# Wo stage of a transformer layer: the sums of blocks of x move from GpSimd to VectorE

**Profiler page.** The page is one execution under the profiler, slowest core; times in us unless marked ns, Lnnn a source line. Parts: engine busy times, 40 slices in busy tenths (PEclk is TensorE's granted clock), DMA queues, the critical chain, the costliest instruction groups (busy, mean ns, idle before and its releaser), DMA issues. The chain is left out here.

```text
span 2330.7 us, 48181 instructions
## 1 busy us (share of the span) xinstructions
PE 2266.7 (97%) x20405; PEld 1245.2 (53%) x20405; DVE 1360.0 (58%) x2080; ACT 848.6 (36%) x1371; POOL 629.2 (27%) x486
## 2 busy tenths in 40 slices
PE   6999999999999999999999999999999999999998
PEld 4555567777777764444444444444444444444443
DVE  7654676676776634778666666666666687000101
ACT  3211056777777672334332323323233322000000
POOL 1533222222222221332433323333333200100010
PEclk9999999999999999999999999999999999999999
DMA  4424032212111103223232232332322497514111
GB/s 172 150 98 104 30 117 56 47 39 56 38 49 47 39 22 100 73 91 102 61 91 75 62 82 58 88 80 56 82 64 68 124 247 203 195 37 136 36 37 37
DMA packets 119128, 195.01 MB, mean 84 GB/s; under 512 B 16256, under 2 KB 83584, under 8 KB 115840
## 3 DMA queue, kind: packets, MB, share of 16 engines
q1 hardware_dynamic: 118912, 191.91, 29.0%
HBM read 141.30 MB, written 50.05 MB: 82 GB/s over the span
## 5 line engine op out<-in xcount | busy, mean ns | idle before, releaser
L168 DVE TENSOR_REDUCE mpart<-b_m 128x4 f32<-128x512 f32 x528 | 327.9, 685 | 161.3 <-PE b_m L155 161.3
L1355 PE MATMUL d_ps<-region,d_wc 128*128 128x512 f16 x1848 | 403.0, 380 | 8.0 <-ACT wos L1491 5.4
L1355 PE MATMUL d_ps<-region,held 128*128 128x512 f16 (+1 forms) x1848 | 382.6, 379 | 0.0
L885 ACT ACTIVATE region<-b_st,k_score 128x512 f32<-128x512 f32 x576 | 349.3, 696 | 88.8 <-PE b_st L827 88.1
L1355 PEld LDWEIGHTS d_ps<-region,d_wc 128*128 128x128 f16 x1848 | 181.1, 98 | 227.7 <-issue 11.8
L1355 PEld LDWEIGHTS d_ps<-region,held 128*128 128x128 f16 (+1 forms) x1848 | 173.8, 99 | 207.0 <-issue 0.4
L848 PE MATMUL av<-region,held 128*32 128x128 f32 x4608 | 233.7, 275 | 0.0
L848 PE MATMUL av<-region,ones 128*32 128x128 f32 x4608 | 231.4, 273 | 0.0
L1739 DVE BATCH_NORM_STATS2 d_o_st<-d_ps 128x6 f32<-128x512 f32 x32 | 20.8, 690 | 312.4 <-PE d_ps L1390 312.4
L991 POOL TENSOR_SCALAR_AFFINE_SELECT region<-region 128x512 f32<-128x512 f32 x128 | 80.4, 635 | 401.9 <-ACT region L885 401.9
L1382 PE MATMUL d_ps<-region,wos 128*128 128x512 f16 x816 | 181.9, 383 | 3.8 <-DMA held<-h_rows 3.8
(11 more groups left out here) (227 smaller groups left out, 3120.3 us busy)
## 6 DMA issues: line engine op xcount, KB each, us to landing
early<-q_rows SPq DMA_DIRECT2D x48, 256.0 KB, 4.2
h_rows<-d_xin SPq DMA_DIRECT2D x42, 256.0 KB, 2.6
h_rows<-d_x SPq DMA_DIRECT2D x42, 256.0 KB, 3.0
wos<-in_gu_sz SPq DMA_DIRECT2D x40, 256.0 KB, 6.8
d_zn<-in_gu_sz SPq DMA_DIRECT2D x40, 256.0 KB, 6.8
early<-in_x SPq DMA_DIRECT2D x16, 512.0 KB, 5.7
q_rows<-wos SPq DMA_DIRECT2D x64, 128.0 KB
d_xin<-in_x SPq DMA_DIRECT2D x16, 512.0 KB, 3.9
```

The source lines that it names most:

```text
L168: nc.vector.tensor_reduce(K.mpart[:, :, l, s - base(l)], bank.rearrange("p (h c) -> p h c", h=GQ), AX.X, ALU.max)\
L885: nc.scalar.activation(p32[:, G % RING, :], ST[G % ST_RING][:], ACT.Exp, scale=K.k_score[:, place_of(u)[1] // 2:place_of(u)[1] // 2 + 1]). ...
L1355: last = nc.tensor.matmul(bank(e, j)[p:p + w, :], wc[c % 2][:, j, a, k, 0:w], K.X[:, 4 * b:4 * b + 4, FACTOR[j], x, k, :], start=(j in OPE ...
```

**Starting point.**

- time, median of 3: 2333.04 us (2330.95 to 2334.55)
- profiled execution: 2332.4 us, span 2330.7 us
- TensorE (PE) busy: 2266.7 us, 97%
- VectorE (DVE) busy: 1360.0 us, 58%
- ScalarE (ACT) busy: 848.6 us, 36%
- GpSimd (POOL) busy: 629.2 us, 27%
- matmuls of the Wo stage (L1401): from 882.8 to 1073.4 us of the span

**Reference program.**

```python
x = x + _layernorm(attn(_layernorm(x), Wq, Wk, Wv, Wo))        # 32 heads, 8 KV heads, RoPE, causal
x = x + _layernorm(ffn(_layernorm(x), gate, up, down))
# attn: ... return out @ Wo.T
# ffn:
Wg, Wu, Wd = (dequantize(q, scale, zero) for ...)
g = jnp.einsum('bsh,ih->bsi', x, Wg)
u = jnp.einsum('bsh,ih->bsi', x, Wu)
h = jax.nn.silu(g) * u
return jnp.einsum('bsi,hi->bsh', h, Wd)
```

**Patch.** All five sums of each pair are formed on VectorE, as those of the last pair were before, right behind the scale and bias of an odd tile's first normalisation. Both parts of the low halves stand behind the second normalisation. ScalarE's first part of the high halves moves behind its normalisation, the second part behind the second deviation. GpSimd keeps only the `combine` calls there.

```diff
@@ scalar, x_high
-                if p < UT - 1:
-                    act.wait_ge(sum_ok, 5 * p + 2 + 3 * part)
-                else:
-                    act.wait_ge(dsum_ok, 2 + 3 * part)
+                act.wait_ge(sum_ok, 5 * p + 2 + 3 * part)
@@ scalar, tile loop
                 complete = i > 1 and i % 2 == 1
-                if complete:
-                    x_high(i // 2 - 1, 0)
                 spread(i)
                 normalise(i)
                 if complete:
-                    x_high(i // 2 - 1, 1)
+                    x_high(i // 2 - 1, 0)
                 if i == NT - 1:
                     keep_m2(0)
                 deviation(i)
+                if complete:
+                    x_high(i // 2 - 1, 1)
@@ vector
-            def x_sums():
-
-                dve.wait_ge(zt_out, NT)
+            def x_sums(p):
+
+                dve.wait_ge(zt_out, 2 * p + 2)
                 for to, a, b, op in SUMS:
-                    nc.vector.tensor_tensor(sums[:, to, :], sums[:, a, :], sums[:, b, :], op).then_inc(dsum_ok, 1)
+                    nc.vector.tensor_tensor(sums[:, to, :], sums[:, a, :], sums[:, b, :], op).then_inc(sum_ok, 1)
@@ vector, tile loop, behind nb of the first normalisation
                 if i > 1 and i % 2 == 1:
-                    x_low(i // 2 - 1)
+                    x_sums(i // 2 - 1)
@@ vector, tile loop, behind zn
                 if i > 1 and i % 2 == 1:
+                    x_low(i // 2 - 1)
                     x_low(i // 2 - 1, 1)
@@ vector, behind the tiles
-            x_sums()
+            x_sums(UT - 1)
@@ gpsimd
-            def x_sums(p):
-                pool.wait_ge(zt_out, 2 * p + 2)
-                for to, a, b, op in SUMS:
-                    nc.gpsimd.tensor_tensor(sums[:, to, :], sums[:, a, :], sums[:, b, :], op).then_inc(sum_ok, 1)
-
-            for p in range(UT - 1):
-                x_sums(p)
-                if p < 2:
-                    for q in ((0, 1), (2, 3, 4))[p]:
-                        combine(0, q)
+            for q in range(5):
+                combine(0, q)
```

More of the change, by code:

```diff
@@ L1081, in phase_tail @@
         nb_ok, std2_ok, rs2_ok = sem("nb_ok"), sem("std2_ok"), sem("rs2_ok")
-        zt_mm, zt_out, sum_ok, dsum_ok = sem("zt_mm"), sem("zt_out"), sem("sum_ok"), sem("dsum_ok")
+        zt_mm, zt_out, sum_ok = sem("zt_mm"), sem("zt_out"), sem("sum_ok")
         x_hi, x_lo = sem("x_hi"), sem("x_lo")
```

**Forecast.** It took VectorE's in-order chain of a tile pair to bound the Wo stage. Gains of 1.3 us (tile 5), 0.5 (tile 7) and 4 to 5 times 0.15 made about 2.5 us: 2330.8 us, range 2326.5 to 2335.5.

**Effect.** About level: a run takes 0.22% less time than it did.

2328.16 us median against 2333.48 us, 14 runs each: ratio 0.9978, 95% interval 0.9970 to 0.9986, so 3 to 7 us faster. The profiled execution took 2328.57 us with a span of 2326.9 us. The first line of this page is that of the busy times, with shares of the span and numbers of instructions.

What follows compares the result with a forecast made beforehand.

Steps and rivals of the forecast that it cites:

- VectorE sets the pace, TensorE's waits are its shadow: Wo stage: TensorE waits 5.46 us at tile 7 and 1.14 us at tile 14, so VectorE's in-order chain sets the end.
- TensorE would hand back at tile 14 what it wins in the middle: Early output of odd tiles shortens TensorE's 5.46 us wait, but it gives the win back at tile 14, waiting for VectorE.
- The account of an ordinary odd tile: VectorE, ordinary odd tile: about 3.1 us of added sums against savings of about 2.0 and 1.05 us; 0.1 to 0.2 us left.
- two savings: VectorE, odd tile: reciprocal wait of 2.25 us shrinks about 2.0 us; residual add without GpSimd beside it, 2.28 to 1.23 us.
- The sum of 2.5 us: Whole gain: 1.3 us at tile 5, 0.5 at tile 7, 4 to 5 other odd tiles at 0.15 us each.
- 1.3 forecast: Tile 5: gain of 1.3 us, as its reciprocal had waited 3.46 us, 1.2 us more, since GpSimd came late to the sums.
- That GpSimd costs VectorE time: Odd tiles: the residual add took 2.28 us beside GpSimd and 1.23 us undisturbed, so moving the sums saves 1.05 us.

**Why the prediction was right: its mechanism held, its sum left out the tile that gained most.**

The main cause: GpSimd's sums slowed VectorE's instructions beside them, and VectorE's in-order chain sets the end of the stage. From the statistics of tile 2 to the first difference of products behind the last tile, that chain fell from 172.07 to 167.26 us, by 4.8 us, and the kernel went from 2333.48 to 2328.16 us. Nearly all of it is one place: tile 2, where VectorE prepares weights and had no sums of its own, became 4.72 us shorter, and all other tiles together 0.09 us. With the casts and subtractions moved as in the change but the sums left on GpSimd, the chain took 171.70 us, 0.4 us less than before, so the other 4.4 us come from moving the sums.

**VectorE sets the pace, TensorE's waits are its shadow: right.** The prediction read this from TensorE's waits for ScalarE's and VectorE's results. With the sums formed twice on VectorE its chain grew by 21.7 us and the time by as much (2349.82 us), though TensorE is busy for 94% of the changed kernel's stretch. The forecast that TensorE would hand back at tile 14 what it wins in the middle held in part: its wait for tile 7 fell from 5.46 to 2.66 us, the one for tile 14 rose only from 1.14 to 1.62 us, and it reached that point 4.4 us earlier, counted from the first Wo matmul, since VectorE's chain itself was shorter. TensorE also ran 24 matmuls faster, 5.35 us in place of 7.06; they took 5.35 us with the sums left on GpSimd in the new order too, where only 0.4 us were won.

**The account of an ordinary odd tile, two savings against 3.1 us of sums, 0.1 to 0.2 us left: right in its result, in part by luck.** The two savings of the prediction, 2.0 and 1.05 us, add up to 0.04 us less than 3.09 us of sums, so by its own numbers nothing was left. Measured, the wait for the reciprocal fell by 1.98 us, the residual add by 1.07 us, and `nb`, the small instruction that forms the normalisation's bias, by 0.23 us, which it had not counted; the sums took 3.01 us from start to start, and tiles 9, 11 and 13 are 0.26 to 0.27 us shorter. Nor are the two savings independent. When the casts and subtractions were moved and the sums stayed on GpSimd, the wait for the reciprocal was gone and tile 9 was no shorter, 14.02 us against 13.92: VectorE then waited 1.27 us for the normalisation, and `nb` met GpSimd at another moment and took 1.14 us in place of 0.39. With the sums left out altogether an odd tile takes 12.01 us, so they cost 1.65 us on VectorE and, in the same order, 2.01 us on GpSimd, which is not in the chain.

**The sum of 2.5 us: short by half** (the forecast of 2330.8 us lies 2.2 us below the 2333.04 us known then). The step that failed is the count of the tiles that GpSimd's sums disturb. The prediction looked at odd tiles alone and gave tile 3 at most 0.15 us. GpSimd forms the sums of pair 0 as soon as ScalarE has copied the transposes, and that is at the end of tile 2 on VectorE, beside the preparation of weights: there five instructions took 8.2 us in place of 2.9, and tile 2 gained 4.72 us. Tile 3 pays for it: neither saving existed there, since its reciprocal had waited 0.27 us and its add had taken 1.22 us before, so it became 3.02 us longer. Tiles 2 and 3 gained 1.7 us together, more than any other place. The terms that were counted came near: tile 5 gained 1.56 us (1.3 forecast), tile 7 0.63 us (0.5), tiles 9, 11, 13 and 15 together 1.16 us (some 0.6); tile 4 lost 0.26 us. In tile 5 the place was another one, though: its residual add had been undisturbed (1.21 us), and it was the first subtraction that had taken 2.90 us, against 1.75 us undisturbed. What was counted came to 3.35 us, and tiles 3 and 4 took 3.28 us of it back; that the time fell clear of its noise is owed to tile 2, which was not counted, so that it fell the way that was forecast is luck in that respect (the range would have held either way). The time fell by 0.22% (0.14 to 0.30%), so whether by more than 0.2%, to which the prediction gave 0.18, is not decided.

**That GpSimd costs VectorE time: right, and shown by itself.** Five additions on GpSimd on a tile that nobody uses, released where the sums had been, made the changed kernel some 19 us slower (2347.91 us; the chain grew by 18.2 us): an ordinary odd tile grew by 2.2 us, `nb` from 0.16 to 0.70 us and the five sums on VectorE from 3.09 to 4.77 us, while the statistics stayed at 1.29 us. The Trainium skill, "SBUF — State Buffer", section "Who interferes with whom", says that an instruction of VectorE with two SBUF inputs contends with a GpSimd instruction that reads SBUF, and that the one that issues second blocks in full. The traces agree: `nb` and the residual add, each with two inputs in SBUF, lost up to 1.1 us, less than the 1.24 us of one GpSimd addition (6.18 us for five), and five sums in a row 1.7 us; the statistics, which read one tensor, lost nothing. The first subtraction, with two inputs too, took 1.74 us beside GpSimd in tile 9 before and 1.75 us undisturbed; there GpSimd's five sums took 7.76 us in place of 6.18.

**Moves of the change that do nothing.** With the first subtraction back ahead of the residual add, and the second cast back ahead of the deviation, the chain is 167.31 us against 167.26, although the second normalisation of an odd tile ends 1.7 us later. In this chain the order inside it made no difference where no wait opened or closed.

**What to carry to other kernels.**

Work on an idle engine is not free if that engine slows the limiting one: price it by the lengths of the limiting engine's instructions beside it, against the same instructions elsewhere in the trace, over all tiles that it overlaps and not only those that use its result. Then look for a wait in the limiting engine's chain and put the work into it: of 3.09 us of sums, 1.4 us cost nothing there. And a wait that disappears is a gain only if the next wait in the chain does not open in its place. The next limit can be near: with the sums left out, VectorE's chain was 8.25 us shorter than the changed kernel's, and VectorE then waited 1.12 and 2.37 us for TensorE's results of tiles 13 and 15.

**What the runs showed of the hardware.**

- The loss beside GpSimd does not shrink with the instruction: `nb`, 128 x 1 elements, went from 0.16 to 1.14 us, the residual add, 128 x 1024, from 1.21 to 2.25 us; each about 1.0 us, in the kernel with the new order and the sums on GpSimd. At other moments of GpSimd's additions `nb` lost 0.23 us (the kernel before) and 0.54 us (the changed kernel with idle additions).
- Which of the two engines loses can change from one instruction to the next. In tile 9 of the kernel before, the first subtraction (128 x 1536) ran beside GpSimd's sums, and there at full speed, as at the last pair, where GpSimd did nothing; the sums beside it took 7.76 us in place of 6.18 (timeline, kernel before):

```profile
1013.47 1.74 DVE L1613 TENSOR_TENSOR region<-held,region 128x1536 f16<-128x1536 f32 x1
...
1096.64 1.75 DVE L1613 TENSOR_TENSOR region<-held,region 128x1536 f16<-128x1536 f32 x1
```

- An operation with one tensor as input can lose too: the unpacking of nibbles (128 x 512 int32) took 1.51 and 1.48 us beside GpSimd's sums and 0.42 us without them. The statistics on PSUM and on SBUF took 1.29 us in either case.
- Five sums of 128 x 512 took GpSimd 6.2 us at its best and 7.76 us beside `nb`, the first subtraction and the residual add, VectorE 3.09 us. The Trainium skill, "GPSIMD Engine Reference", section "4.1 Engine selection", gives about a factor of two for operations with two inputs; the trace agrees, 2.0.
